# Indirect gathers and scatters of two expert stages, with and without a bounds register

## The edit

The registers and the arguments `bounds_check` and `oob_is_err` are gone from all 206 indirect transfers (32 gathers and 32 adding scatters in stage B, 71 gathers and 71 scatters in stage D).

```diff
             nc.gpsimd.memset(zeros[:], 0.0).then_inc(s_zero, 1)
-            last_row = nc.gpsimd.to_reg(TOKENS - 1)
             pool.wait_ge(b_tab, 16 * BLOCKS)
...
                     in_offset=bass.IndirectOffsetOnAxis(ap=idx[:, e:e + 1], axis=0),
-                    bounds_check=last_row, oob_is_err=True,
                 ).then_inc(b_gath[e // 4 % 4], 16)
...
-                    in_=y_b[:, e // 4 % 2, e % 4, :], in_offset=None, bounds_check=last_row,
-                    oob_is_err=True, compute_op=ALU.add,
+                    in_=y_b[:, e // 4 % 2, e % 4, :], in_offset=None, compute_op=ALU.add,
                 ).then_inc(b_sc[e % 2], 16)
...
-            last_token = nc.gpsimd.to_reg(TOKENS - 1)
-            last_result = nc.gpsimd.to_reg(PAIRS + TILES_D * P - 1)
...
-                    in_offset=bass.IndirectOffsetOnAxis(ap=gather_i[:, t:t + 1], axis=0),
-                    bounds_check=last_token, oob_is_err=True).then_inc(e_ld[t % ROWS_D], 16)
+                    in_offset=bass.IndirectOffsetOnAxis(ap=gather_i[:, t:t + 1], axis=0)).then_inc(e_ld[t % ROWS_D], 16)
...
-                    in_=yx_d[:, t % OUT_D, 0, :], in_offset=None, bounds_check=last_result,
-                    oob_is_err=True).then_inc(e_st[t % OUT_D], 16)
+                    in_=yx_d[:, t % OUT_D, 0, :], in_offset=None).then_inc(e_st[t % OUT_D], 16)
```

## The computation

```python
# first mixture: each of 32 experts takes the k = 128 tokens that score highest for it
G_ek, idx_ek = jax.lax.top_k(Sm.T, k)
tokens = xf[idx_ek]                                   # gather
...
y = jnp.zeros((bs, H)).at[idx_ek.reshape(-1)].add(weighted.reshape(-1, H))   # scatter with add

# second mixture: each token goes to its 2 best of 8 experts
weights, indices = jax.lax.top_k(gate_logits, TOP_K)
for e in range(E):
    h = jax.nn.silu(xf @ w1[e].T) * (xf @ w3[e].T)
    out = out + combine[:, e:e + 1] * (h @ w2[e].T)
```

## The kernel as it stood

| | us |
|---|---|
| median of 3 runs | 691.21 |
| lowest and highest of them | 690.84, 692.69 |
| span of the profiled execution, first to last instruction | 688.9 |
| span of stage B, from the first gather to the last scatter's landing | 168.55 to 279.3 |
| span of stage D, from the first gather to the last scatter's landing | 476.03 to 668.7 |

### Its profile

The page is one execution under the profiler, slowest core; times in us unless marked ns, Lnnn a source line. Parts: engine busy times, 40 slices in busy tenths (PEclk is TensorE's granted clock), DMA queues, the critical chain, the costliest instruction groups (busy, mean ns, idle before and its releaser), DMA issues.

```text
span 688.9 us, 13865 instructions
## 1 busy us (share of the span) xinstructions
PE 480.5 (70%) x4937; PEld 372.9 (54%) x4937; DVE 380.1 (55%) x1045; ACT 372.9 (54%) x789; POOL 352.4 (51%) x352
## 2 busy tenths in 40 slices
PE   4998411154755572269999998925998888888854
PEld 1345400121543451146787876404998888787754
DVE  4586688997111112389999999886222121222146
ACT  2488466345212111138878776212787777777733
POOL 3000000001788878266888887002777777777750
PEclk9999555558788777558999999765899999999996
DMA  7012469000446543700000000545111111111229
GB/s 278 2 39 58 107 189 368 27 0 9 108 104 154 104 98 27 251 2 1 3 3 3 2 4 2 135 90 163 47 50 51 50 51 50 51 47 51 50 67 339
DMA packets 40770, 55.77 MB, mean 81 GB/s; under 512 B 10464, under 2 KB 31008, under 8 KB 40320
## 3 DMA queue, kind: packets, MB, share of 16 engines
q1 hardware_dynamic: 29584, 40.64, 18.6%
q0 software_dynamic: 10688, 14.04, 9.6%
q10 hardware_dynamic: 432, 0.23, 0.1%
HBM read 34.99 MB, written 19.89 MB: 80 GB/s over the span
## 4 chain that ended last, share of the span: by engine, by line
POOL 28%; PE 25%; issue 16%; DVE 13%; ACT 9%; DMA 9%; SPq 0%; POOLq 0%; DVEq 0%; ACTq 0%
POOL arena L580 6%; POOL results L610 6%; DMA arena<-normed,gather_i 5%; POOL arena L602 4%; PE psum L1479 4%; PE psum L1451 4%; POOL scratch L524 3%; PE psum L1781 3%; ACT arena_b L1277 2%; PE psum L1765 2%; PE psum L1771 2%; POOL v_x L570 2%; POOL x_tok L563 2%; POOL y_odd L534 2%; ACT arena_b L1275 2%
## 5 line engine op out<-in xcount | busy, mean ns | idle before, releaser
L524 POOL DMA_INDIRECT scratch<-table,idx x32 | 33.7, 1054 | 172.0 <-DVE idx L875 162.5
L1164 DVE TENSOR_TENSOR arena<-arena,psum 128x384 f32<-128x384 f32 x71 | 39.3, 554 | 146.6 <-PE psum L1771 146.6
L602 POOL DMA_INDIRECT arena<-normed,gather_i x71 | 73.7, 1037 | 62.2 <-DVE gather_i L1140 40.8
L610 POOL DMA_INDIRECT results<-arena,dest_i x71 | 72.7, 1024 | 23.8 <-issue 14.7
L1451 PE MATMUL psum<-cst,arena 128*128 128x128 f32 x327 | 57.0, 287 | 28.8 <-DMA arena<-normed,gather_i 25.9
L580 POOL TENSOR_TENSOR arena<-arena,peak 128x1024 f32<-128x1024 f32 x32 | 60.9, 1904 | 25.4 <-DVE peak L987 25.4
L1396 ACT COPY arena_b<-w_sb 128x768 f32 x71 | 58.6, 825 | 22.8 <-issue 21.7
L1765 PE MATMUL psum<-arena,arena_b 128*128 128x128 f32 x426 | 60.5, 279 | 0.0
L1451 PEld LDWEIGHTS psum<-cst,arena 128*128 128x128 f32 x327 | 39.7, 144 | 38.1 <-DMA arena<-normed,gather_i 30.8
L1771 PE MATMUL psum<-arena,arena_b 128*128 128x128 f32 x426 | 60.1, 278 | 0.0
L1781 PE MATMUL psum<-arena 128*128 128x128 f32 x426 | 59.2, 276 | 0.0
(11 more groups left out here) (263 smaller groups left out, 1140.1 us busy)
## 6 DMA issues: line engine op xcount, KB each, us to landing
arena<-in_w_down_dram SPq DMA_DIRECT2D x8, 768.0 KB, 4.6
w_sb<-in_w_dram SPq DMA_DIRECT2D x3, 1536.0 KB, 11.4
table<-extra SPq DMA_DIRECT2D x8, 256.0 KB, 2.3
y_even<-x_tok SPq DMA_DIRECT2D x16, 128.0 KB
y_odd<-zeros SPq DMA_DIRECT2D x4, 512.0 KB
normed<-extra SPq DMA_DIRECT2D x8, 256.0 KB, 2.3
x_image<-x_tok SPq DMA_DIRECT2D x16, 128.0 KB
x_tok<-x_image SPq DMA_DIRECT2D x1, 2048.0 KB, 8.4
```

What stands on the lines that cost most here:

```text
L524: nc.gpsimd.indirect_dma_start(out=rows_b[:, e // 4 % 4, e % 4, :], out_offset=None, in_=table[:, :], in_offset=bass.IndirectOffsetOnAxis( ...
L602: nc.gpsimd.indirect_dma_start(out=rows_d[:, t % ROWS_D, :], out_offset=None, in_=normed[:, :], in_offset=bass.IndirectOffsetOnAxis(ap=gat ...
L610: nc.gpsimd.indirect_dma_start(out=results[:, :], out_offset=bass.IndirectOffsetOnAxis(ap=dest_i[:, t:t + 1], axis=0), in_=yx_d[:, t % OUT ...
L1164: nc.vector.tensor_tensor(act_d[:, b, :], silu_d[:, b, :], psum[:, 4 + b, 0:FF_D], ALU.mult).then_inc(e_act, 1)
```

## Timing with the edit

The kernel now needs 1.5% less time.

The changed kernel has a median of 682.50 us (680.60 to 685.92, 4 runs), the kernel before 691.95 in the runs beside it (690.84 to 693.62). The ratio is 0.9854, with a 95% interval of 0.9820 to 0.9889. Forecast were 684.1 us, a ratio of 0.9897, and a range of 668 to 703. Run again in another group of comparisons the changed kernel gave 0.9885 (0.9841 to 0.9928), which takes in the forecast ratio; the first interval ends just short of it. The profiled execution spans 681.3 us.

The account below looks back on a forecast made before the run. POOL's issue of indirect transfers was taken to bound stages B and most of D; 177 instructions at 0.04 us give 7.1 us (2.0 in B, 5.1 in D), so 691.2 becomes 684.1 us, range 668 to 703.

Parts of the forecast that it names:

- The bound: Stages B and D: POOL's back-to-back issue of indirect transfers sets the time, except where PE binds early in D.
- The count: Stages B and D: 177 of 206 indirect instructions lie on the path, each giving its full saving.
- the pairs of both stages: Alternating scatters and gathers on POOL's path: 40 instructions in stage B, 120 in stage D.
- the 120 of D: Stage D, scatter 0 to gather 70: 60 scatters, 59 gathers and gather 70's own, all on the path.
- Start and end terms: Savings counted at start of B (4 instructions), end of B (6), start of D (4) and end of D (3).
- The size of s: Every indirect transfer in B and D becomes shorter by the same 0.04 us, a choice and not a reading.
- The upper end: Limit on one instruction's saving: adding scatter 1.578 against plain 1.028 us, so 0.55 us or 4.3 ns a row.
- the large saving: Rival: index-by-index test in the loop, 0.13 to 0.27 us saved per instruction, 655.8 us at 0.2; chance 0.13.
- The comparison with 1.28 us: Branching priced at 1.28 us for 128 rows exceeds a whole gather's 1.06, so no branch for every row.
- Landings: Stages B and D: the count would be wrong if landings grew by what descriptor generation loses.
- No change: Rival: test done regardless or beside descriptor writing, under 0.012 us per instruction either way; 691.2 us, chance 0.33.
- Slower: Rival: without a register the generator takes a general form, 0.045 us more per instruction; 699.2 us, chance 0.20.

Follow-up runs that it names:

- the plain scatters: Changed kernel with stage B's scatters overwriting instead of adding, which leaves out the layer's addition; ratio 0.9616 (0.9575 to 0.9657).
- the streams: Kernel before plus extra gathers and scatters without waits, registers on both, either or neither; only durations read: alternating scatters 1.01 to 1.02 us with both, 0.97 to 0.98 with neither.

## Afterwards

### Why the prediction was right, and where it wasn't

**The bound.** Right. POOL's issue set both stages, though POOL had the least busy time. Where it stood still with a releaser, the shorter time gave nothing: the wait ahead of scatter 0 in B grew from 1.60 to 2.01 us, and to 2.16 in the second profile. In D it was 0.77 before, 1.35 after, and 0.47 in the second profile, in which TensorE was busy for 8.85 us ahead of scatter 0 instead of 9.80; so no growth is shown there.

**The count.** Right in the pairs of both stages: the 20 scatters of B by the plain scatters, the gathers of B by the kernel that changes the gathers alone (1.58 us where 20 x 0.075 are 1.5), and the 120 of D (60 of each kind) by the sum 59 x 0.070 + 60 x 0.041 = 6.6 us, where 6.72 were measured. Start and end terms (4s, 6s, 4s, 3s) are too small to be told: 0.42, 0.12 (without the accident), 0.17 and 0.03 us were measured where 0.16, 0.24, 0.16 and 0.12 were forecast, and the start of D alone differs by 0.9 us between two profiles of one kernel. The last one failed in kind: scatters back to back save 0.02 or less each.

**The size of s.** Here the step failed that made it one number. "A shorter median by one and the same 0.04 us" held for the plain scatters alone, and there most of the 0.041 came from the gather's register. Gathers had nearly twice that and adding scatters none. The two errors offset each other: 88 gathers on the path at 0.070 and 0.075 are 6.3 us, 63 plain scatters at 0.041 are 2.6, 26 adding ones nothing, together 8.9 where 7.1 stood. The stretches give 6.9 in stage D (5.1 forecast) and 1.75 in stage B without the last stretch, whose 1.2 are mostly the mask's accident (2.0 forecast for all of B). The medians fell by 9.5 us and, in the second group, the ratio of 0.9885 is 8.0 us, so nothing asks for a second source of the gain. The sum lay near the truth because the chosen 0.04 was between the kinds. That was luck: the rows of before didn't contain it, and the prediction gave a saving of any size less than one chance in two.

**The upper end.** The price of 4.3 ns a row, from the adding scatter, was wrongly read as work on rows. Most of that 0.55 us is fixed for the instruction, and so is the gather's saving. (A fifth of 0.55 is also 0.11, not the 0.13 at which the large saving begins.) The comparison with 1.28 us takes the rows one after another, which no run shows, and so it doesn't rule out a branch for every row. What speaks against one in a gather is that its saving doesn't fall from 64 to 32 rows.

**Landings.** They did not grow by what the generation lost. Gather 3 of stage B landed 2.54 us after its start (2.62 in the earlier trace rows), gather 70 of stage D 3.50 us (3.59 in the earlier trace rows). PE begins to wait for gathers later, as forecast: at 524.69, 34.7 us behind scatter 0, against 521.87 and 30.8.

**The rivals.** No change: refuted. The trace also disagrees with what the Trainium skill (DMA: Bandwidth & Descriptors, Anatomy of one DMA — SWDGE (gpsimd) path) says of the generation's size beside the completion: of the 2.54 us of gather 3, POOL's record takes about 0.95. Slower: refuted, no line has a longer median by more than 0.001. Large saving: a saving of 0.13 was not reached by any form.

**Why** a gather pays a fixed 0.05 to 0.08 us for a register, a scatter 0.01 to 0.03 in a stream, and why a scatter is longer behind a gather that has one, is not settled. The Trainium skill (GPSIMD Engine Reference, Instruction dispatch) says that a core of GpSimd starts on the next instruction as soon as its own share is done. If the cores share the two sides of a transfer, a gather's late one could reach into the scatter's record. No run here shows the cores apart, so this is an idea and not a finding.

### What to carry to other kernels

Read the engine that issues indirect transfers in its own stage: back-to-back records with an idle time that has no releaser mean that each saved nanosecond counts once for each instruction, whatever the busy shares say. Take the limit register off indirect gathers whose indices are known to be good, as here; on scatters it was worth next to nothing. Where the issuing engine waits for the first result, and again near the end, one more gather ahead took a whole pair off the path. And keep VectorE's operations with two SBUF inputs away from the engine's indirect transfers where these bound the stage: with the two additions held back the end of stage B was 1.3 to 2.5 us shorter, though the whole execution's time can't tell it.

### What the runs showed of the hardware

- Without the register a plain scatter of 32 rows takes POOL 0.88 us and one of 128 rows 0.99: a row costs 1.2 ns, and an estimated 0.84 us is fixed. Gathers take 0.887 and 1.004. So fewer rows save little.
- The bounds register costs a gather 0.053 to 0.075 us, with no fall from 64 to 32 rows; an adding scatter in stage B nothing, an isolated one of 128 rows 0.029.
- A scatter's record was 0.02 to 0.03 us longer behind a gather with a register than behind one without in stage D, and 0.01 to 0.02 in the streams.
- Two additions of 1.22 us on VectorE stretched a scatter from 1.54 to 3.87 us. In eight of ten profiles the long scatter took the time that it lay beside the additions plus 1.44 to 1.46 us; the plain one took 0.85 more than that, and one profile doesn't fit.
